# Expert weights read in place by TensorE and copied by VectorE instead of GpSimd

## The diff under test

TensorE reads the down weights of the slot's expert straight from `w_dn`, at an address that it computes from the expert's number, which it loads into a register of its own. The four buffers `w_down`, GpSimd's copy into them and the semaphore `e_wd` are gone. The copy of the gate and up weights into `w_cur` is now made by VectorE, after `h` and `y_go` of its step, and VectorE loads the expert's number for it. GpSimd has nothing to do in the slots. The waits for the weights and for `slot_expert` move to the engines that now read them.

```diff
-        w_dn = sb("w_dn", [P, E0, 2 * D])
+        w_dn = sb("w_dn", [P, E0, 2, D])
...
-        w_down = h_s[:, 0].rearrange("p k (q c) -> p (k q) c", c=2 * D)
...
+            pe.wait_ge(s_slot, 8)
+            expert = {}
+
             def routed(i, c):
+                if c == 0:
+                    expert.clear()
+                if slot_live(i, c) and c not in expert:
+                    expert[c] = pe.value_load(slot_expert[0:1, ds(8 * i + c, 1)], min_val=0, max_val=E0 - 1)
                 if slot_live(i, c + 2):
...
                 if slot_live(i, c):
                     wait(pe, e_h, i, 8, c + 1, SLOTS)
-                    wait(pe, e_wd, i, 8, c + 1, SLOTS)
                     wait(pe, e_y, i, 8, c - 1, SLOTS)
                     for k in range(2):
                         last = pe.matmul(ps[6 + c % 2][:, 0:P], h[:, c % 2, P * k:P * (k + 1)],
-                                         w_down[:, c % 4, D * k:D * (k + 1)], start=(k == 0), stop=(k == 1))
+                                         w_dn[:, ds(expert[c], 1), k, :], start=(k == 0), stop=(k == 1))
                     last.then_inc(e_dn, 1)
 
+            pe.wait_ge(s_wgu, 16 * 2 * NB)
+            pe.wait_ge(s_wdn, 16 * NB)
...
# VectorE, at the end of its routed(i, c)
+                if slot_live(i, c + 2):
+                    expert = dve.value_load(slot_expert[0:1, ds(8 * i + c + 2, 1)], min_val=0, max_val=E0 - 1)
+                    wait(dve, e_gu, i, 8, c + 1, SLOTS)
+                    dve.tensor_copy(w_cur[:, c % 2, :], w_gu[:, ds(expert, 1), :]).then_inc(e_w, 1)
...
+            dve.wait_ge(s_slot, 8)
+            dve.wait_ge(s_wgu, 16 * 2 * NB)
             over_slots(dve, routed)
...
-            def expert_weights(i, c):
-                if slot_live(i, c + 2):
-                    expert = pool.value_load(slot_expert[0:1, ds(8 * i + c + 2, 1)], min_val=0, max_val=E0 - 1)
-                    wait_first(pool, mem["own_pool"], e_gu, i, 8, c + 1, SLOTS)
-                    pool.tensor_copy(w_cur[:, c % 2, :], w_gu[:, ds(expert, 1), :]).then_inc(e_w, 1)
-                    wait_first(pool, mem["own_pool"], e_dn, i, 8, c - 1, SLOTS)
-                    pool.tensor_copy(w_down[:, (c + 2) % 4, :], w_dn[:, ds(expert, 1), :]).then_inc(e_wd, 1)
-
-            pool.wait_ge(s_slot, 8)
-            pool.wait_ge(s_dn, NB)
-            pool.wait_ge(s_wgu, 16 * 2 * NB)
-            pool.wait_ge(s_wdn, 16 * NB)
-            over_slots(pool, expert_weights)
```

More of the change, by code:

```diff
@@ L906, in layer0_experts @@
         e_t, e_xt, e_gu, e_silu, e_h = sem("e_t"), sem("e_xt"), sem("e_gu"), sem("e_silu"), sem("e_h")
-        e_w, e_wd, e_dn, e_y = sem("e_w"), sem("e_wd"), sem("e_dn"), sem("e_y")
+        e_w, e_dn, e_y = sem("e_w"), sem("e_dn"), sem("e_y")
         N8 = SLOTS // 8
@@ L956, in weights @@
                     sp.dma_start(w_gu[:, e, MID0:2 * MID0], dram["w_up0"][:, e, :]).then_inc(s_wgu, 16)
-                    sp.dma_start(w_dn[:, e], dram["w_down0"][:, e].rearrange("p e k d -> p e (k d)")).then_inc(s_wdn, 16)
+                    sp.dma_start(w_dn[:, e], dram["w_down0"][:, e]).then_inc(s_wdn, 16)
             over_batches(sp, weights)
```

## What the kernel has to compute

```python
def _swiglu(x, gw, uw, dw):
    return jax.nn.silu(x @ gw) * (x @ uw) @ dw
b, s, h = hidden_states.shape
x = hidden_states.reshape(-1, h)
shared_out = _swiglu(x, shared_gate_w, shared_up_w, shared_down_w)
logits = x @ gate_w
topk_ids = jnp.argmax(logits, axis=-1)
...
order = jnp.argsort(topk_ids)
sorted_x = xs[order]
g = _grouped_mm(sorted_x, routed_gate_w, tokens_per_expert)
u = _grouped_mm(sorted_x, routed_up_w, tokens_per_expert)
d = _grouped_mm(jax.nn.silu(g) * u, routed_down_w, tokens_per_expert)
inv = jnp.argsort(order)
routed_out = d[inv]
return (shared_out + routed_out).reshape(b, s, h)
```

## Where the time went without the edit

| | before |
|---|---|
| median of 3 runs | 1978.88 us (1976.64 to 1981.19) |
| profiled execution, its own time | 1981.19 us |
| span of its profile | 1979.5 us |
| TensorE busy | 1833.6 us (93%) |
| VectorE busy | 1352.1 us (68%) |
| ScalarE busy | 1003.6 us (51%) |
| GpSimd busy | 649.7 us (33%) |
| mean granted TensorE clock | 0.969 |

### One profiled run, no edit

One profiled execution on the slowest core, in us unless ns is written; L12 is line 12 of the kernel. 1 busy time (PEld: TensorE's weight loads), 2 busy tenths in 40 slices (PEclk: granted clock), 3 DMA queues, 4 the chain that ended last, 5 costly groups with the idle time before them and its releaser, 6 DMA issues. The chain is left out here.

```text
span 1979.5 us, 40896 instructions
## 1 busy us (share of the span) xinstructions
PE 1833.6 (93%) x11608; PEld 1357.4 (69%) x11608; DVE 1352.1 (68%) x3235; ACT 1003.6 (51%) x1920; POOL 649.7 (33%) x807
## 2 busy tenths in 40 slices
PE   3999999999999999838999869999999999999996
PEld 2566666666666666426899847888888888888885
DVE  5888888888888887478734336666666666666654
ACT  1555555555555555422344335555555555555552
POOL 2222222222222222206666533333333333333311
PEclk9999999999999999858999979999999999999998
DMA  5262222222222222104623210000000000000000
GB/s 153 85 201 68 64 64 63 64 63 64 64 64 63 64 63 75 42 0 151 200 80 89 85 42 6 12 11 11 11 11 11 11 11 11 11 11 11 11 6 11
DMA packets 106335, 105.52 MB, mean 53 GB/s; under 512 B 13576, under 2 KB 76424, under 8 KB 106024
## 3 DMA queue, kind: packets, MB, share of 16 engines
q1 hardware_dynamic: 102184, 96.44, 16.4%
q0 software_dynamic: 4096, 8.40, 1.4%
HBM read 58.58 MB, written 46.14 MB: 53 GB/s over the span
## 5 line engine op out<-in xcount | busy, mean ns | idle before, releaser
L490 ACT ACTIVATE probs<-ps_b 128x512 f32<-128x512 f32 (+1 forms) x704 | 364.5, 561 | 337.3 <-PE ps_b L321 328.8
L550 DVE TENSOR_REDUCE neg_part<-ps_a 128x4 f32<-128x512 f32 x640 | 406.8, 685 | 55.5 <-PE ps_a L300 51.7
L685 POOL TENSOR_SCALAR_AFFINE_SELECT probs<-probs 128x512 f32<-128x512 f32 x256 | 163.7, 639 | 562.2 <-ACT probs L490 562.2
L300 PE MATMUL ps_a<-k_z,q_pk 128*128 128x512 f32 x640 | 316.8, 498 | 10.4 <-DVE neg_part L550 10.4
L321 PE MATMUL ps_b<-q_max,k_z 128*128 128x512 f32 (+3 forms) x1024 | 287.4, 336 | 6.6 <-ACT probs L490 6.0
L321 PEld LDWEIGHTS ps_b<-q_max,k_z 128*128 128x128 f32 x1024 | 183.1, 190 | 72.8 <-ACT probs L490 51.5
L337 PE MATMUL ps_o<-probs,v_pk 128*32 128x512 f32 (+3 forms) x2048 | 192.5, 448 | 0.0
L300 PEld LDWEIGHTS ps_a<-k_z,q_pk 128*128 128x128 f32 x640 | 123.2, 193 | 56.3 <-DVE neg_part L550 41.1
L1462 PE MATMUL ps<-xn,phi_k 128*128 128x130 f32 x1024 | 118.5, 276 | 0.0
L1462 PEld LDWEIGHTS ps<-xn,phi_k 128*128 128x128 f32 x1024 | 116.0, 191 | 0.1
L1346 POOL TENSOR_TENSOR qn_lo<-phi_q,qn_hi 128x512 fp32r<-128x512 f32 x64 | 93.7, 1476 | 61.2 <-ACT qn_hi L1558 59.9
(11 more groups left out here) (287 smaller groups left out, 4047.1 us busy)
## 6 DMA issues: line engine op xcount, KB each, us to landing
k_z<-k_scratch SPq DMA_DIRECT2D x256, 48.0 KB
q_pk<-q_scratch SPq DMA_DIRECT2D x256, 48.0 KB
k_scratch<-kq_hi SPq DMA_DIRECT2D x32, 256.0 KB, 2.8
q_scratch<-kq_hi SPq DMA_DIRECT2D x32, 256.0 KB, 2.9
x_sorted<-zeros SPq DMA_DIRECT2D x12, 512.0 KB, 4.8
x_in<-x_sorted SPq DMA_DIRECT2D x24, 256.0 KB, 2.8
y_sorted<-y_go SPq DMA_DIRECT2D x24, 256.0 KB, 2.4
k_scratch<-kq_lo SPq DMA_DIRECT2D x16, 256.0 KB, 2.8
```

What stands on the lines that cost most here:

```text
L300: pe.matmul(bank, q_pk[:, ga, s * P:(s + 1) * P], k_z[:, ga, :, kb * P:(kb + 1) * P], start=kb > s, stop=True, skip_group_check=True).then ...
L490: act.activation(probs[:, s % 2, h0:h0 + heads, 0:n], ps_b[score_bank(B_BANKS, UNITS, g, u)][:, 0:heads * n].rearrange("p (h c) -> p h c", ...
L550: dve.tensor_reduce(neg_part[:, ga % 2, s, :, kb], ps_a[score_bank(A_BANKS, BLOCKS, ga, k)][:].rearrange("p (h c) -> p h c", h=GH), AX.X, ...
L685: pool.affine_select(out=diag, in_=diag, compare_op=ALU.is_ge, fill=0.0, base=0, pattern=[[0, GH], [-1, P]], channel_multiplier=1).then_in ...
```

## Timing with the edit

The edit cost 1.2% of the run time.

The changed kernel took 2002.20 us (median of 4 runs, 2000.55 to 2005.94) against 1980.04 us before (4 runs, 1976.64 to 1983.01): a ratio of 1.0115, with a 95% interval of 1.0093 to 1.0138. That is 22 us more. The profiled execution has a span of 2002.6 us (1979.5 before).

What follows compares the result with a forecast made beforehand. The prediction took TensorE, busy 58.00 of 58 us, as the bound in the slots; about 0.1 us of added serial work per slot times 96 gave 10 us, so 1979 + 10 = 1989 us, range 1976 to 2020 us.

Steps and rivals of the forecast that it cites:

- What bounds the stage: In the 96 routed-expert slots: TensorE is the bound, busy 58.00 of 58 us; GpSimd's removed copies (613 and 401 ns) were hidden.
- slower side: Whole kernel: slower than before by over 0.2%, given a chance of 0.60.
- The strongest way to the other side: In the slots: both loads hide entirely and the stage starts or ends earlier without GpSimd's waits; at best 4 to 6 us, 1974 us.
- The bad case: TensorE's sequencer can't run ahead, so the full 0.5 us is exposed in part of the slots; 2015 us or more.
- 0.1 us per slot, in the middle, times 96 makes 10 us: In the slots: 0.05 to 0.15 us of added serial work comes through per slot, giving 1979 + 10 = 1989 us.
- just fits: TensorE's sequencer: 0.5 us of load work passes between h (1050.42) and the next slot's transpose (1051.28), if it can run ahead.
- If it can run ahead of the array: Condition on TensorE's sequencer, between issuing the down matmuls and the next transpose, for its 0.5 us load to fit.
- VectorE's side: From y_go's start at 1050.34, load ends near 1050.85, copy near 1051.28; reading matmuls start at 1051.38, leaving no slack with a semaphore.

## Afterwards

### Why the size was wrong and the direction right

**The main cause.** The kernel became 22 us slower because TensorE's sequencer now loads the expert's number from SBUF in every slot, at a place where it has no lead over the array. With TensorE's part of the change alone (the load and the down weights read in place, GpSimd still copying gate and up) the kernel took 2002.23 us, the same as with the whole change (2002.20 us), and eight slots took 14.10 us in both, against 11.60 us before. The bare load, put into the kernel before and its value left unused, cost 15.6 us. Moving the load in TensorE's part to where its sequencer has a lead took back 13.3 of 23.7 us. Without a load, the address steps left 1.6 us (ratio 1.0009, not clear of zero), and reading the weights in place at a fixed index left nothing (1977.52 against 1978.10 us). The 2.50 us in eight slots times 12 turns make 30 us; the trace has 27.0 us between the first transpose and the last y_go. Most of the difference is in the first eight slots (13.0 us before and 13.8 after, from h to h). They ran at a lower granted clock (mean 0.74 before and 0.85 after from 987 to 1000 us), and TensorE itself is slower there: before, it ran 25 matmul instructions in 5 us at 0.50 and 48 at 1.00.

**What bounds the stage: right for before, and it stopped being so.** The prediction began from TensorE busy for 58.00 of 58 us. Nothing that the change removed lay on that path. Taking GpSimd's down copy away without any load on TensorE left the time where it was (1977.52 against 1978.10 us); its gate and up copy was not taken away by itself. After the change TensorE is busy for 53.77 us of the same stretch, at the same clock of 1.00.

**Direction and range: right.** 2002.2 us lies inside 1976 to 2020 us, on the slower side, which had 0.60. The strongest way to the other side (both loads hide) did not happen. The bad case (the full 0.5 us exposed in part of the slots, 2015 us or more) comes near to what the trace shows in kind: 0.52 us more in a pair of slots, about 25 us over 48 pairs. Its reason, that the sequencer can't run ahead at all, was not what happened.

**The step that failed: 0.1 us per slot, in the middle, times 96 makes 10 us.** The eight slots show 2.50 / 8 = 0.31 us per slot. The prediction held 0.5 us of sequencer work against 0.86 us of room between h (1050.42) and the next transpose (1051.28) and called it "just fits". In the trace after, h ends at 1060.88 and the transpose starts at 1062.03: 1.15 us. The room was moreover read in the slot at the loop's turn, where the sequencer had steps of its own to run before the transpose (the kernel before, from 1050.4 to 1051.1 us):

```profile
L936 PEldq ALU_OP  x1: 32/32/32, 1050.5 to 1050.5; - x1
L936 PEldq COMPARE_BRANCH  x1: 208/208/208, 1050.6 to 1050.6; - x1
```

The prediction had counted the load, its register steps and its assertion. It had left out the address steps of the down matmuls and their issue ahead of the load, and the time between the sequencer's records, which sum to 0.66 us while 1.12 us pass. Behind the transpose the next matmuls start 0.22 us later instead of 0.10, as the sequencer passes their waits only then; before, it had done so while the array was busy.

**Why the delay shows in the pace.** TensorE's program holds a chain that closes over two slots: h of slot c, the down matmuls' issue, the load, the transpose, the gate and up matmuls of slot c + 2, silu, h of slot c + 2. The traces give 0.96 us before and 1.37 us now from the end of h to the start of those matmuls (1050.42 to 1051.38, 1060.88 to 1062.25). Two slots, a pair, took 2.90 us, set by the array, and now takes 3.42 us, set by the chain, as the starts of every second group of gate and up matmuls show:

```profile
1063.77 1.08 PE L1042 MATMUL ps_e<-x_t,w_cur 128*128 128x128 f32 x8
...
1067.19 1.08 PE L1042 MATMUL ps_e<-x_t,w_cur 128*128 128x128 f32 x8
...
1070.66 1.06 PE L1042 MATMUL ps_e<-x_t,w_cur 128*128 128x128 f32 x8
...
1072.75 0.14 PEld L1036 LDWEIGHTS ps_e<-ident,x_in 128*128 128x128 f32 x1 [0.78 <-issue]
...
1074.50 1.06 PE L1042 MATMUL ps_e<-x_t,w_cur 128*128 128x128 f32 x8
```

The pairs are 3.42, 3.47 and 3.84 us apart. The last holds the loop's branch, where the transpose waits 0.78 us for issue: the sequencer's compare-and-branch, 208 ns at 1071.5, stands between the down matmuls and the load. Without a lead of the sequencer the branch shows too. That the branch is the reason is read from its place, once in eight slots, and was not tried by itself.

**"If it can run ahead of the array": it can, up to a wait.** In the changed kernel with TensorE's load moved ahead of the wait for h, the load starts at 1066.8, when the eight gate and up weight loads have just begun (1066.75), so the sequencer had passed all of them. The Trainium skill, page "TensorE: Matmul & The Clock Gate", section "Architectural detail: the array is 16× 32×32, not 1× 128×128", gives TensorE's queue a depth of 64 instructions; the trace agrees in so far as 16 weight loads and matmuls fit. What it can't pass is the wait for h, and the change put the load right behind what waits for h. Moving TensorE's load ahead of that wait took TensorE's part alone from 2002.23 to 1988.90 us, 13.3 of its 23.7 us. In the changed kernel the same move gave only 6.2 us (1996.01 us), and with VectorE's load moved to the start of its step as well 17.7 us (1984.54 us).

**VectorE's side: near in size, wrong in how it adds.** The copy took 427 ns, as forecast from the cast, and the load 306 ns. The prediction counted 0.94 us from the start of y_go to the end of the copy, 0.10 us ahead of the matmuls that read it; the trace after has 1.06 us (1060.80 to 1061.86). With VectorE's part alone (its load and the gate and up copy, TensorE unchanged) the kernel did lose 14.2 us (1992.72 us). But this does not add to TensorE's: it lies under TensorE's longer chain, where the copy ended at 1061.86 and its readers started at 1062.25. The prediction had not foreseen that a load can take more than twice its usual time. With VectorE's part alone 22 of 87 loads did, 8.7 us in all, and once the load was early VectorE's part added nothing to the pace (8 slots in 12.67 us with it and 12.68 us without).

**What stays open.** Moving loads early never brought the time back to before: 6.6 us remain in the best version. With TensorE's part alone and its load early, the trace puts 0.88 of the 1.08 us that eight slots took longer on a load that runs into a store of y_sorted and on the slot at the loop's branch; neither was isolated in a run. The executions also differ by up to 4 us in when they reach the slots, in code that no version changed.

### What to carry to other kernels

A register load is short beside a copy (302 against 427 ns here), but it stands in the sequencer's program, and here the transpose behind it stood ready and waited: look for where the sequencer last waited, and put the load ahead of that wait, not behind it. TensorE was busy all the time before the change, and its sequencer still had only as much lead as its last wait left it, so work added to that sequencer is to be held against the gap from that wait to the next issue, with everything issued in between and the gaps between its records. The costs on the two engines that feed this loop did not add (23.7 and 14.2 us alone, 22 us together); the longer chain set the pace, and shortening it uncovered the other. And an event that coincides with a slow instruction is its cause only as far as it holds when one of the two is missing: the last slots, in which no x_in is loaded any more, had the slow loads too.

### What the runs showed of the hardware

- A load from SBUF into a register took 290 ns on GpSimd, 302 on TensorE and 306 on VectorE in the median. It took 377 to 727 ns, on all three engines, when it started 0.70 to 1.47 us behind the issue of a store from SBUF to DRAM (256 KB of y_sorted): 211 of 211 loads in the ten traces. With such a store alone, the data moved from 0.92 to 1.95 us behind the issue. Neither the store's issue itself (a load started with it at 1066.1 in the changed kernel took 299 ns) nor an x_in load into SBUF did this. That the store's transfer is the reason is read from this timing; no run took the store away. Each kernel's first load on an engine, ahead of any store, was slow as well (492 to 564 ns), for a reason that stays open. The Trainium skill, page "DMA: Bandwidth & Descriptors", section "Latency and other measured facts", gives about 600 ns as the floor of such a load. Here the measurement decides: half of that is the rule, and 600 ns and more are reached only behind a store.
- An address made from the loop's counter or a loaded register took one step of 46 to 60 ns per matmul on TensorE's sequencer (for each matmul of the program, which the profile shows as two instructions). Two of them per slot, without a load, cost 0.22 us in 8 slots.
- TensorE read its moving operand from the large tensor of all experts as fast as from a small buffer: with a fixed index 8 slots took 11.60 us, as before the change.
